# Cross-attention with image tokens on one core: head pairs permuted for long key and query transfers, batch scores moved early in the step, and a new prologue

### What is the reference?

```python
# x (8,256,320), context (8,120,512): 112 text rows and 8 image rows; 20 heads of 16
q = split_heads(hidden_states @ w_q); k = split_heads(text @ w_k); v = split_heads(text @ w_v)
out_text = merge_heads(softmax(q k^T / 4) v)
mask_ip = ip_mask(bbox, ...)            # 0 or -10000 for each query and image token
k_ip = split_heads(ip_h @ w_k_ip); v_ip = split_heads(ip_h @ w_v_ip)
out_ip = merge_heads(softmax(q k_ip^T / 4 + mask_ip) v_ip)
out = (out_text + out_ip) @ w_out + b_out + hidden_states
```

### What was edited?

The columns of the query and key weights are put in another order on the host, so that after the projection a partition holds one row of a pair for three pairs in a row. The rows are stored in DRAM as the score products read them: the high query and key rows are stored twice. A batch's keys are then fetched by 4 transfers and its queries by 2; its queries are stored by 4 instead of 2. `shifts` moves from ScalarE's queue to SyncE's, behind the fetches of the step. In a step, `score_a` and `score_b` come two at a time, the output projection between them, and the image transposes go into `b_bank` behind the last exponential; `project_q` stands around `queries_first`. In the prologue, the first queries are loaded and projected after the second of four key chunks, all weights but two are loaded without waiting, keys are kept for all batches in one tile, and the value projections stand between the scores of batch 0.

```diff
-        k_dram = nc.dram_tensor("k_dram", (2, PAIRS, 2, DH, B, KEYS), F32, kind="Internal").ap()
-        q_dram = nc.dram_tensor("q_dram", (2, 2, DP // 32, 32, S), F32, kind="Internal").ap()
+        k_dram = nc.dram_tensor("k_dram", (B, 2, 3, DH, 4, XC, KEYS), F32, kind="Internal").ap()
+        q_dram = nc.dram_tensor("q_dram", (2, 2, 3, DH, 4, XC, S), F32, kind="Internal").ap()
...
+        def ip_banks(b):
+            return b_bank if exists(b + 1) else spare
...
+            load_keys(0)
+            load_keys(1)
+            sp.dma_start(x_raw[:], xT[0]).then_inc(x_in, 16)
+            sp.dma_start(wq_raw, wq).then_inc(wq_in, 16)
+            load_keys(2)
+            load_keys(3)
...
             def store_queries(c, k):
...
+                for done, tile, blocks in ((qh_done, q_h, slice(0, 3, 2)), (ql_done, q_l, slice(1, 2))):
                     sp.wait_ge(done, 2 * (c + 1))
+                    for ab in range(2):
+                        src = tile[64 * ab:64 * ab + 64].rearrange("p m n -> p (m n)").bitcast(F32)
+                        dst = q_dram[k, ab, blocks].rearrange("b d j m n -> (d j) b (m n)")
+                        sp.dma_start(dst, src.unsqueeze(1).to_broadcast(list(dst.shape))).then_inc(q_stored, 16)
...
+            def store_keys(batches, stored):
+                one = batches.stop - batches.start == 1
+                for tile, blocks in (((kc_h, slice(0, 2)), (kc_l, slice(2, 3))) if one else
+                                     ((kc_h, slice(0, 1)), (kc_h, slice(1, 2)), (kc_l, slice(2, 3)))):
+                    for ab in range(2):
+                        src = tile[64 * ab:64 * ab + 64, batches].rearrange("p b m n -> p b (m n)").bitcast(F32)
+                        dst = k_dram[batches, ab, blocks].rearrange("c b d j m n -> (d j) b c (m n)")
+                        sp.dma_start(dst, src.unsqueeze(1).to_broadcast(list(dst.shape))).then_inc(stored, 16)
...
+            def step(b, k):
+                if exists(b + 2):
+                    store_queries(b + 2, k)
...
+                residual(b)
+                if exists(b + 2):
+                    sp.wait_ge(b_ready, PAIRS * b + EARLY)
+                    keys(b + 2, k, 0)
+                    queries(b + 2, k, 0)
+                if exists(b - 1):
+                    store(b - 1)
+                if exists(b + 2):
+                    sp.wait_ge(b_ready, PAIRS * (b + 1))
+                    keys(b + 2, k, 1)
+                    queries(b + 2, k, 1)
+                if exists(b + 1):
+                    shifts(b + 1, 1 - k)
...
+            store_keys(slice(2, B), k_stored[2])
+            sp.wait_ge(vipn_done, 1)
+            for part in range(2):
+                sp.wait_ge(qs_in[part], 16)
+                queries(1, 1, part)
+            sp.dma_start(vip_dram.rearrange("k b n -> (k b) n"), vipn[:]).then_inc(vipn_stored, 16)
+            shifts(0, 0)
...
                 score_a(c, 1 - k, 0)
                 score_a(c, 1 - k, 1)
+                if exists(b - 1):
+                    outputs(b - 1)
...
                 score_b(b, k, 0)
                 score_b(b, k, 1)
-                if exists(b - 1):
-                    outputs(b - 1)
-                score_a(c, 1 - k, 2)
-                transpose_ip(b)
-                both(2, 3)
-                if exists(b - 1):
-                    pe.wait_ge(pil_done, 2 * (b + 1))
-                    project_out(b - 1, 0)
-                both(3, 4)
...
+                both(2)
+                both(3)
+                out_half(0)
+                both(4)
+                both(5)
                 text_out(b, 0)
...
+                both(6)
+                out_half(1)
+                both(7)
+                both(8)
+                both(9)
+                text_out(b, 1)
                 transpose_max(c)
+                text_out(b, 2)
+                pe.wait_ge(p_done, PAIRS * (b + 1))
+                transpose_ip(b, b_bank)
                 if exists(b + 3):
...
+                    project_q(b + 3, [0])
                 queries_first(b)
+                if exists(b + 3):
+                    project_q(b + 3, [1, 2])
...
+            project_k(0)
+            project_k(1)
             pe.wait_ge(high, Q_SPLIT)
             pe.wait_ge(low, Q_SPLIT)
+            project_q(0)
+            project_k(2)
+            pe.wait_ge(ql_done, 2)
+            image_keys()
+            project_k(3)
             pe.wait_ge(kl_done, 1)
+            project_q(1)
...
+            fill = [lambda: project_v(3), image_values, lambda: project_v(4), lambda: project_v(5), lambda: project_v(6)]
+            for g in range(GROUPS):
+                score_a(0, 0, 2 * g)
+                score_a(0, 0, 2 * g + 1)
...
+                fill[g]()
```

More of the change, by code:

```diff
@@ L83, in constants, with column_order @@
     return c
+def column_order():
+    order = []
+    for m in range(XC):
+        for ab in range(2):
+            for d in range(DH):
+                for j in range(4):
+                    if j < 2:
+                        order.append(DH * (2 * (XC * j + m) + ab) + d)
+                    elif m < 2:
+                        order.append(DH * (2 * (2 * XC + 2 * (j - 2) + m) + ab) + d)
+                    else:
+                        order.append(D)
+    return order
 def build(nc, xT, x, ctxT, ctx_ipT, bbox, wq, wk, wv, wk_ip, wv_ip, w_out, b_out, consts, out):
@@ L129, in build @@
         rq = late[:, 3 * QT * D + GROUPS * S:3 * QT * D + GROUPS * S + QT * H].rearrange("p (t h) -> p t h", t=QT)
[L130 to L133, removed]
+        kc_h, kc_l = (late[:, n * B * XC * KEYS:(n + 1) * B * XC * KEYS].bitcast(F32R)
+                      .rearrange("p (b m n) -> p b m n", b=B, m=XC) for n in range(2))
         box = sb("box", [P, B, BOX, 4])
@@ L221, in build @@
+        KEY_SPLIT = [split_keys(j) for j in range(2)]
+        Q_SPLIT = split_of(wq_in, 16, wq_h[:], wq_l[:], wq_raw)
+        KEY_SPLIT += [split_keys(j) for j in range(2, CC)]
+        split_of(kip_in, 32, cip_h[:], cip_l[:], cip_raw[:])
+        K_SPLIT = split_of(kip_in, 32, wkip_h[:], wkip_l[:], w_raw[:, 1])
+        V_SPLIT = split_of(wv_in, 16, wv_h[:], wv_l[:], wv_raw)
+        vip_w_raw = w_raw[:, 0].rearrange("p j n -> p (j n)")[:, 0:CC * D].rearrange("p (j n) -> p j n", j=CC)
         wvip_h, wvip_l = (w[:, :, 0:D] for w in (wkip_h, wkip_l))
-        EARLY = 6
+        wo_raw = ctx_raw[:, 0:XC, 0:D]
@@ L225, in build, with rows_of, pairs_of @@
+        WO_SPLIT = split_of(wo_in, 16, wo_h[:], wo_l[:], wo_raw)
+        VIP_SPLIT = split_of(vip_w_in, 16, wvip_h, wvip_l, vip_w_raw)
+        EARLY = 2 * XC
         pair_parts = (slice(0, EARLY), slice(EARLY, PAIRS))
+        def rows_of(rows, part):
+            return (rows[:, 0:2].rearrange("r j m n -> r (j m n)") if part == 0 else
+                    rows[:, 2:4, 0:2].rearrange("r j m n -> r j (m n)"))
+        def pairs_of(tile, part):
+            t = tile[:, pair_parts[part], :]
+            return (t.rearrange("r a n -> r (a n)") if part == 0 else
+                    t.rearrange("r (j m) n -> r j (m n)", m=2)).bitcast(F32)
@@ L244, in _, with load_keys @@
         def _(sp):
-            for j in range(CC):
+            def load_keys(j):
                 sp.dma_start(w_raw[:, 0, j, :], wk[:, j, :]).then_inc(wk_ctx_in[j], 16)
                 sp.dma_start(ctx_raw[:, j, :], ctxT[:, j, :]).then_inc(wk_ctx_in[j], 16)
+            load_keys(0)
[4 more added lines that the diff above has]
+            load_keys(3)
             sp.dma_start(cip_raw[:], ctx_ipT).then_inc(kip_in, 16)
@@ L250, in _, with load_x, keys @@
             sp.dma_start(con[:], consts).then_inc(con_in, 16)
[L251 to L265, removed]
+            sp.dma_start(wv_raw, wv).then_inc(wv_in, 16)
+            def load_x(c):
+                sp.wait_ge(xl_done, c)
+                sp.wait_ge(xh_done, c)
+                sp.dma_start(x_raw[:], xT[c]).then_inc(x_in, 16)
+            def keys(c, k, part):
                 for ab in range(2):
-                    r = 32 * blk + DH * ab
-                    sp.dma_start(ks[k][r:r + DH, pairs, ab, :].bitcast(F32),
-                                 k_dram[blk % 2, pairs, ab, :, c, :].rearrange("p d n -> d p n")).then_inc(ks_in[part], 16)
+                    rows = slice(3 * DH * ab, 3 * DH * (ab + 1))
+                    sp.dma_start(pairs_of(ks[k][rows, ab], part),
+                                 rows_of(k_dram[c, ab].rearrange("b d j m n -> (b d) j m n"), part)
+                                 ).then_inc(ks_in[part], 16)
             def store_queries(c, k):
@@ L280, in queries @@
             def queries(c, k, part):
[L281 to L285, removed]
+                sp.wait_ge(q_stored, 16 * 4 * (c + 1))
+                sp.dma_start(pairs_of(qs[k][0:STACK], part),
+                             rows_of(q_dram[k].rearrange("a b d j m n -> (a b d) j m n"), part)).then_inc(qs_in[part], 16)
@@ L287, in store, with shifts @@
+            def shifts(c, k):
```

(198 more changed lines are left out.)

250 lines of the change are left out of this document (109 added, 141 removed).

### What did one profiled run look like?

The page is one execution under the profiler, slowest core; times in us unless marked ns, Lnnn a source line. Parts: engine busy times, 40 slices in busy tenths (PEclk is TensorE's granted clock), DMA queues, the critical chain, the costliest instruction groups (busy, mean ns, idle before and its releaser), DMA issues.

```text
span 229.5 us, 4034 instructions
## 1 busy us (share of the span) xinstructions
PE 186.4 (81%) x1416; PEld 157.9 (69%) x1416; DVE 137.7 (60%) x318; ACT 108.9 (47%) x218; POOL 65.8 (29%) x65
## 2 busy tenths in 40 slices
PE   0699999893779928899699969968996996999794
PEld 0699999792766618768587766857776665767563
DVE  0779896454196133773865778387576658654342
ACT  3663672223175222475545547554553555355640
POOL 9012061001407040084037107402822026016120
PEclk9999999998597975899999999999998899799999
DMA  6999154969588669337907662693684176003011
GB/s 220 375 357 299 68 182 113 267 139 269 126 297 211 173 162 235 117 69 188 320 12 161 188 226 57 163 261 107 153 210 148 30 178 171 1 4 96 25 57 57
DMA packets 35267, 37.26 MB, mean 162 GB/s; under 512 B 11184, under 2 KB 32432, under 8 KB 35120
## 3 DMA queue, kind: packets, MB, share of 16 engines
q1 hardware_dynamic: 34896, 36.68, 55.9%
q10 hardware_dynamic: 352, 0.33, 0.5%
HBM read 25.22 MB, written 11.45 MB: 160 GB/s over the span
## 4 chain that ended last, share of the span: by engine, by line
PE 49%; DMA 15%; DVE 12%; SPq 11%; ACT 7%; issue 4%; ACTq 0%; DVEq 0%
PE spare L380 16%; PE t_banks L506 7%; DMA q_dram<-q_l 7%; SPq L268 5%; PE b_bank L475 5%; PE t_banks L380 4%; PE a_bank L449 4%; PE t_banks L514 3%; DVE pip L880 3%; DVE ctx_hl L880 3%; PE t_banks L533 3%; PE a_bank L380 3%; SPq L284 2%; PE b_bank L380 2%; DVE late L984 2%
## 5 line engine op out<-in xcount | busy, mean ns | idle before, releaser
L764 ACT ACTIVATE raw<-b_bank 112x512 f32<-112x512 f32 x76 | 43.4, 600 | 52.1 <-PE b_bank L475 51.6
L943 DVE TENSOR_REDUCE negmax<-a_bank 128x4 f32<-128x448 f32 x80 | 49.7, 621 | 21.6 <-PE a_bank L449 20.6
L1094 POOL TENSOR_TENSOR x_l<-x_raw,x_h 128x768 fp32r<-128x768 f32 x8 | 15.9, 1993 | 84.8 <-ACT x_h L713 84.8
L380 PE MATMUL spare<-wo_h,ctx_hl 128*128 128x320 f32 x80 | 21.7, 340 | 12.9 <-DVE pip L880 12.8
L380 PEld LDWEIGHTS spare<-wo_h,ctx_hl 128*128 128x128 f32 x80 | 14.6, 199 | 16.1 <-DVE pip L880 14.3
L506 PE MATMUL t_banks<-raw,vt 112*32 112x256 f32 x312 | 22.3, 397 | 1.2 <-ACT raw L764 1.2
L449 PE MATMUL a_bank<-ks,qs 96*128 96x240 f32 x80 | 16.8, 311 | 3.8 <-DMA qs<-q_dram 2.9
L380 PE MATMUL spare<-x_l,wq_h 128*128 128x256 f32 x72 | 19.9, 291 | 0.0
L449 PE MATMUL a_bank<-key_w 96*128 96x240 f32 x80 | 17.9, 315 | 2.0 <-DVE ips L946 1.2
L449 PEld LDWEIGHTS a_bank<-ks,qs 96*128 96x128 f32 x80 | 13.1, 208 | 6.6 <-DMA qs<-q_dram 3.5
L380 PE MATMUL spare<-x_h,wq_h 128*128 128x256 f32 x48 | 14.6, 305 | 3.6 <-POOL x_l L1094 3.6
(11 more groups left out here) (131 smaller groups left out, 414.9 us busy)
## 6 DMA issues: line engine op xcount, KB each, us to landing
x_raw<-xT SPq DMA_DIRECT2D x8, 384.0 KB, 4.7
q_dram<-q_h SPq DMA_DIRECT2D x8, 384.0 KB, 4.6
q_dram<-q_l SPq DMA_DIRECT2D x8, 384.0 KB, 5.0
late<-x SPq DMA_DIRECT2D x8, 320.0 KB, 4.8
qs<-q_dram SPq DMA_DIRECT2D x12, 192.0 KB, 3.4
key_w<-q_dram SPq DMA_DIRECT2D x12, 192.0 KB, 3.5
out<-late SPq DMA_DIRECT2D x7, 320.0 KB, 2.6
raw<-ctxT SPq DMA_DIRECT2D x4, 448.0 KB, 5.6
```

What stands on the lines that cost most here:

```text
L380: mm = pe.matmul(out_ap, lhsT, rhs, start=start and n == 0, stop=stop and n == len(products) - 1, **more)
L764: nc.scalar.activation(probs[:, p, :], b_banks(b)[p % len(b_banks(b))][0:TEXT, :], ACT.Exp, scale=SCALE).then_inc(p_done, 1)
L943: nc.vector.tensor_reduce(negmax[:, t, :, 2 * g:2 * g + 2].rearrange("p a q -> p q a"), s[:, :, 0:TEXT].rearrange("p (q a) n -> p q a n", ...
L1094: sub = lambda o, a, b: nc.gpsimd.tensor_tensor(o, a, b, ALU.subtract)
```

### How fast was the old version?

| what | value |
| --- | --- |
| time, median of 3 runs | 234.65 us (233.48 to 235.96) |
| the profiled execution, its time and its span | 231.58 us, 229.5 us |
| TensorE busy (share of the span) | 186.4 us (81%) |
| VectorE, ScalarE, GpSimd busy | 137.7, 108.9, 65.8 us |
| granted TensorE clock, mean | 0.94 |
| DMA: packets, bytes | 35267 (32432 under 2 KB), 37.26 MB |

### What did the forecast say?

TensorE was taken to bound the steady steps and transfers everything before them. Gains of 7 us (start), 7 us (steps 1 to 4) and 2 us (steps 5 and 6), 16 us from the profiled 231.6, gave 219 us as a median, range 211 to 229.

### Faster or slower?

New time over old: 0.9366, so faster.

| | before | after |
| --- | --- | --- |
| median (range) | 234.06 us (232.58 to 235.96) | 219.56 us (218.84 to 222.45) |
| profiled execution, time and span | 231.58, 229.5 us | 218.84, 216.9 us |
| TensorE busy | 186.4 us (81%) | 182.6 us (84%) |
| DMA: packets, bytes | 35267, 37.26 MB | 21226, 42.39 MB |

The ratio is 0.9366, with a 95% interval of 0.9267 to 0.9465: 14.5 us less. Executions of one kernel differ by some per cent, so ratios are of the faster ones, and single parts of the change are judged by steps at full clock. (Of the times of the steps before, 107.2 us and those behind it are cuts ahead of the last transposes of a step; step 2's first scores are at 108.45.) A mark that both traces have once in the prologue and once in each of steps 0 to 6 is the transpose of the row maxima, `transpose_max`. Between these marks lie

The account below looks back on a forecast made before the run.

Parts of the forecast that it names:

- the steady step: Steps 1 to 4: waits of 2.1 and 0.5 us go, 0.7 us returns at the end; 1.8 us a step, 7 us.
- the prologue and step 0: Before step 1: fewer issues, longer packets; first scores about 40 us, step 0 near 61, step 1 near 80: 7 us.
- Steps 5 and 6, and the end: Steps 5 and 6: shift rows' 4.0 us transfer lies behind more TensorE work, 2 us; last step left as it is.
- The long transfers: Prologue: fewer issues and longer packets should bring the first scores to about 40 us.

Follow-up runs that it names:

- three of the other runs: Kernel after with image transposes back in the spare banks (224.67 us), query projection whole ahead of `queries_first` (223.94 us), or both (232.02 us).
- the trace with the 16 us wait: Kernel after with the late key store issued behind batch 1's query rows, the image values' store and batch 0's shift rows: 226.01 us, ratio 0.973.

### Why was the prediction right on the time, and wrong on where it came from?

The forecast was 219 us, by 7 us from an earlier start of the steps, 7 us from four steady steps and 2 us from steps 5 and 6; 219.56 was measured. These 16 us were taken from a profiled execution of 231.58 us, which fell by 12.7 us; about 3 us were put back for the median, and the median fell by 14.5. The steps gave more than forecast and the start gave nothing; that the two errors nearly cancelled is luck.

**The main cause of the gain: two waits taken out of each step.** In a step of 20.2 us TensorE waited 2.1 us, ahead of the output projection, until the image probabilities had left the PSUM banks that the projection needs, and 0.5 us for VectorE's normalised rows. The change puts the image transposes in banks that are free at the step's end, and sets two thirds of the query projection behind the transposes that the normalisation waits for. The step became 17.55 us. With the banks alone put back as they were it took 18.48 us, with the projection alone 18.95, with both 20.35, and then the kernel took 232.0 us, 0.994 of the time before. So these two make the gain of the steady steps; the pairwise order of the scores and the long transfers, still there in that run, gave none by themselves.

**The step mis-sized: the steady step.** The prediction took 2.6 us of waits and gave back 0.7 us for the end of the step, where the image transposes wait for the last exponential. Both waits went, and none of TensorE shows at the end of the step, where text products and a third of the query projection stand in between. About 0.4 us came back elsewhere, ahead of two pairs of scores: idle time fell by 2.2 us, from 3.1 to 0.9. The rest is a term that the forecast did not have: TensorE's busy time fell from 17.13 to 16.68 us for the same work, and with both edits taken back it was 17.0 again; what makes it fall is not shown. So the step gained 2.66 us where 1.8 was forecast, and the four intervals from the transpose of the row maxima in step 1 to that in step 5 took 70.2 instead of 80.8 us: 10.6 us, not 7.

**The step that failed: the prologue and step 0.** The prediction had first scores at 40 us, step 0 at 61 and step 1 at 80 instead of 87.0. The first scores came so in five other runs with that prologue, at 40.3 to 40.8 us; in the profiled execution they came at 42.8, at a granted clock of 0.92 up to there. But step 0 started at 69.7 and step 1 at 93.0 us, and in three of the other runs, with the prologue unchanged, at 65.1 to 66.0 and 89.7 to 90.4. The prediction had rightly seen that the late key store grows from 1.8 to 3.3 MB, but counted only this store against the queue. The queue was full: from the first scores to step 0 it was busy for 0.92 of the time with 253 GB/s, 6.8 MB in 26.9 us. The change also put the whole of that store ahead of the query rows of batch 1, where four of its six transfers had stood behind them, and TensorE waited 9.5 us for these rows before step 0. In step 0 the queue did not run empty either, as the prediction had supposed; 190 GB/s over 23.3 us are 4.4 MB, the doubled store of queries, the image values for all heads, and the rows of batch 2, whose queries landed 15 us after their issue. With two of the six transfers of the key store left out, 1.1 MB, steps 0 and 1 started, in the one profile of it, 4.0 and 3.7 us ahead of the mean of four with the whole store, outside their scatter. By an estimate from the 253 GB/s, 1.1 MB are 4.4 us, which fits: what stands in the queue holds the start. With the store moved behind the query rows, step 0 started at 57.0 us, but step 1, which reads rows of batch 2 from that store, at 96.3, and the kernel took 226.0 us.

Of the 6.0 us by which step 1 started later, 4.3 were back when it transposed its row maxima. That part of the step took 12.15 us at a granted clock of 1.00, where before it took 16.49 us at 0.80, 0.9 us of them in a wait that the change takes out. So at that point the kernel was 1.6 us behind, where the forecast had step 1 begin 7 us ahead. Why the clock was full there is not shown.

**Steps 5 and 6, and the end.** They have no query projection; the forecast was 2 us, from the transfer of the shift rows that lies behind more work. The intervals between the marks (the transposes of the row maxima) of steps 4, 5 and 6 took 17.53 instead of 20.10 and 16.24 instead of 19.44 us. The first still holds step 4's projection and is counted above; the second, 3.2 us, is the gain to hold against the 2. Little of it is the shift rows': before, TensorE waited 0.5 us for them in that interval. Its idle time fell by 0.9 us, since the wait of 2.1 us for the banks went but one of 1.4 us for the normalised rows came, with no projection to cover it. The other 2.3 us are busy time, 14.01 instead of 16.35 us, at a granted clock of 1.00 instead of 0.91. So the source named for the 2 us was wrong; with banks and projection both put back, and the clock at 1.00, the interval took 17.03 us. The last step was to stay as it was; from the mark of step 6 to the end it took 0.4 us less.

**The long transfers** were expected to help the start. With their doubled stores they did not: the old layout with the new order of work had step 1 at 89.8 us, within the 89.7 to 93.0 of the new one. They pay elsewhere. With the old 18 transfers of a batch, later steps were 18.2 to 18.8 us instead of 17.5, and the one from step 5 to step 6 was 18.0 instead of 16.2, since SyncE, at 0.42 to 0.49 us for one issue, got to the shift rows late and TensorE waited for them, 3.5 us in four steps; the kernel took 221.3 us, 0.955 of the time before instead of 0.937. The Trainium skill, "DMA: Bandwidth & Descriptors", section "Issuing engines are not separate DMA queues", says that starting transfers from several engines saves only the sequencer's time to start them. The traces agree on what that time can be worth: nine issues of 0.42 to 0.49 us, about 4 us, in front of a transfer that TensorE waits for. The old layout with the shift rows back on ScalarE's queue was not tried.

**Left open.** Whether the new prologue is any better than the old one with these steps was not measured; with the changed steps step 1 started 2.6 to 6.0 us later than before, and how much of that is the order of the projections and how much the bytes is known only for the 1.1 MB. Why both waits undone together cost 2.8 us a step, and one at a time 0.94 and 1.41, is seen in the waits (2.0 and 1.0 us against 1.3 and 1.0), but what made the first of them longer was not isolated.

### What carries over to other kernels?

Look for the bank that two stages share, and for the work that can stand behind an instruction whose result another engine must first process: here 2.6 us of such waits in a step of 20.2 were nearly all to be had, with no less work. Weigh a layout that stores rows twice by the bytes that stand in the queue ahead of the next stage, over all transfers and not just the largest. And once steps are short, count the issues of a queue in front of its most urgent transfer.

### What did the runs show of the hardware?

Where the queue was full, at a DMA share of 0.92, issuing took longer: SyncE took 1.9 to 2.3 us for each of the last four transfers of the late key store, and 0.42 to 0.49 us for each of nine in a row in a step with the old layout. Shorter packets went with a lower rate: 253 GB/s at a DMA share of 0.92 with the new rows, 197 at 0.82 with the old.

TensorE's granted clock fell to 0.51, the half level of 1.2 GHz, in the window in which it had waited 16 us for query rows. The same wait of 2 us a step went with both levels. Before the change, steps 2 to 4 kept 1.00 with it, and the two intervals behind them had 0.92 and 0.91; in the first of the two the eight output products right behind the wait took 2.50 us instead of 1.44 (two rows of the chain of waits, start, length, what):

```profile
155.55 1.44 PE spare L380 x8
...
175.81 2.50 PE spare L380 x8
```

With both waits put back, two steps had 0.92 and took 21.9 and 21.8 us, and two others kept 1.00 and took 20.4. The Trainium skill, "TensorE: Matmul & The Clock Gate", Part 1, says that the throttled state is the default and activity releases it; the trace with the 16 us wait agrees with that: 0.51 in the window with the wait, 0.98 over the 70 us of work behind it.
